# Roots of two batches taken together on ScalarE in the pointer stage of a graph network kernel

**Profiler page.** The page is one execution under the profiler, slowest core; times in us unless marked ns, Lnnn a source line. Parts: engine busy times, 40 slices in busy tenths (PEclk is TensorE's granted clock), DMA queues, the critical chain, the costliest instruction groups (busy, mean ns, idle before and its releaser), DMA issues. The chain is left out here.

```text
span 11736.7 us, 143863 instructions
## 1 busy us (share of the span) xinstructions
PE 7001.0 (60%) x21502; PEld 4334.7 (37%) x21502; DVE 6257.6 (53%) x25333; ACT 4474.0 (38%) x15400; POOL 8415.6 (72%) x8690
## 2 busy tenths in 40 slices
PE   4688667867665555555556555555555556665221
PEld 4566566655432323333333232323333323343110
DVE  6577897989744444444444444444444444585222
ACT  5689666988522222222222222222222222364221
POOL 6675765747677777777777777777777777775777
PEclk7666667979877877777777778777877787886555
DMA  7998885668744333333333333333333333464222
GB/s 249 305 252 243 271 278 173 222 210 298 236 156 127 116 116 115 117 115 118 113 116 117 115 118 115 118 114 116 117 114 118 115 116 117 150 203 138 70 71 61
DMA packets 970336, 1804.93 MB, mean 154 GB/s; under 512 B 412878, under 2 KB 423548, under 8 KB 970061
## 3 DMA queue, kind: packets, MB, share of 16 engines
q1 hardware_dynamic: 687725, 1384.14, 34.8%
q0 software_dynamic: 282336, 418.19, 14.6%
HBM read 1070.12 MB, written 738.89 MB: 154 GB/s over the span
## 5 line engine op out<-in xcount | busy, mean ns | idle before, releaser
L365 POOL DMA_INDIRECT r_g<-y_t,idx_s x5768 | 5477.4, 950 | 1945.6 <-issue 1859.7
L1948 DVE SCALAR_TENSOR_TENSOR r_F<-r_g,scan_s,r_F 128x96 f32<-128x96 f32 x5488 | 1770.8, 323 | 3973.2 <-DMA r_g<-y_t,idx_s 3039.9
L2077 ACT ACTIVATE H<-r_pu,kc_e 128x96 f32 (+1 forms) x5474 | 1340.3, 355 | 5494.5 <-PE r_pu L2049 5459.4
L2049 PE MATMUL r_pu<-r_S,ident 128*128 128x384 f32 x2688 | 1709.3, 782 | 2812.8 <-DVE r_S L1950 2812.8
L2049 PEld LDWEIGHTS r_pu<-r_S,ident 128*128 128x128 f32 x2688 | 669.5, 274 | 3555.7 <-DVE r_S L1950 3227.2
L1950 DVE SCALAR_TENSOR_TENSOR r_S<-r_S,scan_s,r_g 128x96 f32<-128x96 f32 x5488 | 1724.0, 314 | 0.0
L2031 PE MATMUL r_pu<-H,ident 128*128 (+2 forms) x2744 | 1511.3, 642 | 90.7 <-DMA r_c<-c_t 85.1
L2032 PE MATMUL r_pu<-r_c,ident 128*128 128x384 f32 (+1 forms) x2744 | 1333.4, 573 | 0.0
L2031 PEld LDWEIGHTS r_pu<-H,ident 128*128 128x128 f32 x2744 | 766.2, 280 | 750.9 <-issue 631.0
L2032 PEld LDWEIGHTS r_pu<-r_c,ident 128*128 128x128 f32 x2744 | 660.1, 241 | 551.5 <-issue 345.7
L365 POOL DMA_INDIRECT e_kv<-kv_t,idx_s x392 | 421.5, 1075 | 244.5 <-issue 126.3
(11 more groups left out here) (337 smaller groups left out, 12313.5 us busy)
## 6 DMA issues: line engine op xcount, KB each, us to landing
r_c<-c_t SPq DMA_DIRECT2D x686, 384.0 KB
y_t<-H SPq DMA_DIRECT2D x672, 384.0 KB, 2.4
r_g<-y_t,idx_s POOLq DMA_INDIRECT x5880, 2.4
kv_t<-n_kv SPq DMA_DIRECT2D x49, 776.0 KB, 6.5
y_t<-d_yx SPq DMA_DIRECT2D x98, 384.0 KB
agg_t<-e_S SPq DMA_DIRECT2D x49, 416.0 KB, 4.5
x1s_t<-e_xb SPq DMA_DIRECT2D x50, 384.0 KB, 5.0
h_t<-e_h SPq DMA_DIRECT2D x50, 384.0 KB, 5.3
```

Source lines behind the costliest of these rows:

```text
L365: G.indirect_dma_start(out=to(j), out_offset=None, in_=table, in_offset=bass.IndirectOffsetOnAxis(ap=idx_s[:, h, j:j + 1], axis=0)).then_i ...
L1948: own.add(V.scalar_tensor_tensor(out=Fp[:], in0=g[:, j, :], scalar=scan_s[:, h, j, 1:2], in1=Fp[:], op0=ALU.mult, op1=ALU.add))
L2049: last = T.matmul(pu[h % 2][g][:], ident[:], S[:, h % 2, 4 * g:4 * g + 4, :], start=False, stop=True)
L2077: last = A.activation(v[:, j, :], pu[h % 2][j // 4][:, j % 4, :], ACT.Copy, scale=k[:, j, 0:1])
```

**Old kernel.**

- Time, median of 3 runs: 11742.35 us (11739.47 to 11744.47)
- Profiled execution: its own time / its span: 11738.41 us / 11736.7 us
- Busy in the span: PE, PEld, DVE: 60%, 37%, 53%
- Busy in the span: ACT, POOL: 38%, 72%
- Scatters of the pointer stage (L812): 392, the first at 562.0 us, the last at 1123.9 us

**Task.**

```python
def _layernorm(x, axis=-1, eps=1e-05):
    m = jnp.mean(x, axis=axis, keepdims=True)
    v = jnp.var(x, axis=axis, keepdims=True)
    return (x - m) / jnp.sqrt(v + eps)
...
    E = (edge_attr @ We + be)                  # first layer, for every edge
...
    combined = jnp.concatenate([x, aggregated], axis=-1)
    update = _gelu(combined @ uW1 + ub1) @ uW2 + ub2
    h = x + update
    mu = jnp.mean(h, axis=-1, keepdims=True)
    var = jnp.mean(jnp.square(h - mu), axis=-1, keepdims=True)
    return (h - mu) * jax.lax.rsqrt(var + 1e-05) * ln_g + ln_b
...
h = jnp.maximum(_layernorm(x, axis=-1), 0.0)   # before every layer
```

**Modification.** A helper runs a sub-stage for two batches in every second tick: for an odd batch it runs the batch before and then this one, for an even batch nothing, but for the last, which runs alone. ScalarE's two root sub-stages use it and stand at the head of the tick, with lags 5 and 3 (4 and 2 before), so both fall in the same ticks. ScalarE's first norm moves from lag 3 to 4 and its second from 4 to 6. On VectorE the two reciprocals move from lags 3 and 4 to 4 and 6, the update from 3 to 4 and the second statistics from 3 to 4. SyncE's list is as before; its store of batch t - 7 waits for the second norm.

```diff
+        def in_pairs(run, total=NB):
+
+            def both(b, n, h):
+                if h % 2 == 1:
+                    run(b - 1, n, h - 1)
+                if h % 2 == 1 or isinstance(b, int) and b == total - 1:
+                    run(b, n, h)
+            return both
...
-                    skewed(act, (0, turned(0)),
-                           (4, lambda b, n, h: ln_root(act, b, mv2[:, h], rn2[:, h], s_mv2, s_sd2)),
-                           (3, norm), (0, gelu(0)), (-3, slots), (4, norm2), (-1, gelu(1)),
-                           (2, lambda b, n, h: ln_root(act, b, mv[:, h], rn[:, h], s_mv, s_sd)), (0, turned(1)))
+                    skewed(act, (5, in_pairs(lambda b, n, h: ln_root(act, b, mv2[:, h], rn2[:, h], s_mv2, s_sd2))),
+                           (3, in_pairs(lambda b, n, h: ln_root(act, b, mv[:, h], rn[:, h], s_mv, s_sd))),
+                           (0, turned(0)), (4, norm), (0, gelu(0)), (-3, slots), (6, norm2), (-1, gelu(1)),
+                           (0, turned(1)))
...
-                    skewed(dve, (3, scale), (3, evict(1)), (2, add(0)), (4, scale2), (2, stats), (3, update),
-                           (0, evict(0)), (1, add(1)), (3, stats2))
+                    skewed(dve, (3, evict(1)), (4, scale), (2, add(0)), (6, scale2), (2, stats), (4, update),
+                           (0, evict(0)), (1, add(1)), (4, stats2))
```

**Forecast.** The prediction took a ScalarE and TensorE ring with both table loads to bound the pointer stage. 1.0 us less for some 45 batches, 45 us, less about 3 us gave 42 us: 11,700 us, range 11,670 to 11,730.

**Effect.** The kernel now needs 3.6% more time.

| | before | after |
|---|---|---|
| Time, median of 5 runs | 11741.36 us | 12168.62 us |
| Ratio after to before, 95% interval | | 1.0362 (1.0348 to 1.0376) |
| Profiled execution: own time / span | 11738.41 / 11736.7 us | 12169.58 / 12167.9 us |

A forecast was written before the change was run, and what follows sets the result against it.

The forecast's parts named there:

- Both table loads pace a batch, and pairs save about 1.0 us of it: Pointer stage: two 1.28 us table loads lie in ScalarE's 12.40 us batch ring; pairing roots gives 11.4 us, 1.0 less.
- A floor of 11.2 us a batch by the transfers and of 10.8 by the scatters: Pointer stage: DMA transfers need about 11.2 us a batch, GpSimd's 8 scatters 10.8, so the ring's 10.7 is not quite reached.
- about 3 us for a pipeline that is one or two batches longer at the end: End of the pointer stage: one or two more batches of pipeline cost about 3 us of the 45 us gained.
- The way to a slower kernel, given a chance of 0.06: SyncE's queue: stores two batches later delay loads, TensorE waits, 12.8 us a batch, ending at 11,762 us; chance 0.06.

**Why the prediction was wrong.**

The main cause of the measured 427 us: the change moves the second norm two ticks back, and SyncE's stores of its result keep their place in SyncE's list. Ahead of the change SyncE found that norm long done; now it stands waiting for it, 416.8 us of 700, and behind it in the list stands the store that frees the edge product's buffer. VectorE's eviction waits for that buffer (395.1 us of 700), and the roots, reciprocals and norms of the next tick wait behind that eviction. A batch takes 22.84 us for 12.29. With the second norm and its reciprocal alone moved, in the kernel before, the time was the same (12168.3 us). With the edge store moved ahead of the wait, in the kernel after, the whole slowdown went (11684.94 us, 0.9947 of the kernel before, interval 0.9930 to 0.9963).

Step by step:

- **Both table loads pace a batch, and pairs save about 1.0 us of it.** The changed kernel can't show this, as another ring set its pace. With the edge store issued earlier a batch took 11.12 us, 1.17 less than before the change, with 13 loads of each kind in 300 us where there were 25 and 24. Batches without the loads took 9.5 and 10.0 us and batches with them 11.7 and 13.2, for 9.5 and 11.8 in the prediction. The stage was 39 us shorter, for 42 predicted. This fits the step but does not isolate it: the clock was higher there, and the hidden products of a batch took 0.44 us less in sum. That this kernel's total lies below the 11,700 us predicted for the change is luck and no support for the step: some 29 us come from a later stage, which was shorter in every variant, also without pairs. Each load took 1283 ns in the traces before and after. The Trainium skill (page "ScalarE activation tables: per-element evaluation and per-set limits", section "What a function is on this engine") states that functions of different sets are one such load, 1283 ns, apart; the trace agrees.
- **A floor of 11.2 us a batch by the transfers and of 10.8 by the scatters.** With the edge store earlier the DMA share was 1.05 in 900 to 1000 us, and GpSimd made 72 scatters in 100 us, 8 in 11.1 us. That kernel sits where these two estimates put it; which of them, or ScalarE, held it there was not tried. In the changed kernel itself neither played a part, with the DMA share at 0.45.
- **The step that failed: "about 3 us for a pipeline that is one or two batches longer at the end".** The new lags were priced as a longer tail only. What they change is how many ticks a ring of waits spans. The ring of eviction, first norm, second norm, its store, edge store and eviction again is 22 us long in the trace after. By the lags it closed over three ticks with the second norm at lag 4 (some 7.4 us each, an estimate from the 22 us, hidden below a batch's 12.3); at lag 6 it closes over one, and 22 us became the period. No row of the kernel before shows that ring, because nothing waited on it; it has to be read from the lags and waits in the code.
- **The way to a slower kernel, given a chance of 0.06:** stores that come late in SyncE's list hold up the loads behind them, TensorE waits, and a batch takes 12.8 us. This named the right queue, and stores that come late, but the wrong thing behind them. In 700 to 1400 us of the changed kernel no engine waits for a load. With the loads left behind the same stores and only the edge store moved, a batch took 11.12 us, so late loads were not the cause. What mattered behind the stores was another store, whose end frees a buffer. The edge store's issue is 0.37 us long in the trace, and the store lands 6.0 us after it was issued (median). The Trainium skill (page "Perfetto Trace Analysis", section "Per-instruction lifecycle: what the profiler-reported window actually captures") states that a DMA's whole data movement lies outside its bar in the profile. This trace agrees: the bar of the edge store at 1026.43 us is 0.37 us long, and the eviction that waits for it starts at 1032.50 us.
- **A rival that the prediction did not name** is that the paired roots make ScalarE and VectorE wait for each other, 386 us in 700 us of the trace after. With the roots taken one by one and all else as in the change, ScalarE still waited 144.7 us of 300 for the statistics ahead of its roots, and the kernel took 12209.7 us. These waits are the ring's, passed on.

It is not shown that the pairing alone, without the other moves, gains 39 us. No kernel had the earlier edge store and single roots. With the stores of the norm's result moved two ticks later instead, the slowdown also went, but a batch took 12.64 us, 0.35 more than before the change, and SyncE waited for the update at its loads of x.

**What to carry to other kernels.**

When a sub-stage moves to a later tick, write down for every ring of waits it belongs to how many ticks the ring spans before and after, and divide the ring's latency by that number; a ring that spans one tick sets the period. An engine that only issues transfers is part of such rings, since what stands in its list waits for whatever stands ahead of it: here a buffer came free so late that VectorE waited 12.7 us a batch for it, because the store that frees it stood behind one whose data were not ready. When a consumer moves back, move the transfers that wait for it, or put those that free buffers ahead of them.

**What the runs showed of the hardware.**

The granted clock of TensorE was 0.52 in 900 to 1000 us of the changed kernel (PE busy 57 us of 100) for 0.60 before (86 us). In the kernel with the edge store issued earlier it was higher, 0.69, at much the same busy time (83.5 us). Both levels can be seen within one stretch of that kernel: four hidden products took 1.88 us at 804.17 us and 3.62 us at 816.25 us, about a factor of two, as 2.4 to 1.2 GHz. TensorE had stood idle for 1.07 us until its transposes at 803.72 us, just ahead of the first four, and for 4.88 us until those at 815.39 us, just ahead of the second.

A stage far from the change became shorter. From the first gather of the last propagation round to the first gather of the last layer's edge pass, the profiled execution of the kernel before took 602.0 us (10119.8 to 10721.8 us), the changed one 572.5 us (10579.7 to 11152.2 us), and the four other kernels 571.1 to 573.8 us, the one that differs from the kernel before in two lags alone among them. The code of this stage is the same in all. The loss is spread over the stage: GpSimd started 70 or 71 gathers in each 100 us from 10,320 to 10,620 us of the kernel before, and 75 or 76 from 10,680 to 11,080 us of the changed one. This is why 459 us more in the pointer stage are 431 us more in the span. What causes it was not tried and stays open.
